# Expert rows placed batch by batch into 128-row pages in DRAM, instead of one sort after the last batch

**Trace summary.** One profiled execution on the slowest core, in us unless ns is written; L12 is line 12 of the kernel. 1 busy time (PEld: TensorE's weight loads), 2 busy tenths in 40 slices (PEclk: granted clock), 3 DMA queues, 4 the chain that ended last, 5 costly groups with the idle time before them and its releaser, 6 DMA issues.

```text
span 433.2 us, 7965 instructions
## 1 busy us (share of the span) xinstructions
PE 378.0 (87%) x2708; PEld 273.7 (63%) x2709; DVE 241.1 (56%) x609; ACT 148.2 (34%) x179; POOL 153.6 (35%) x231
## 2 busy tenths in 40 slices
PE   6999969999989999989999889924799999999970
PEld 5765548665567656467656587814467777777760
DVE  3472347855357855267854467679325465555561
ACT  2235621444542345523335502060223323233220
POOL 2052211123241132241132380152604666666652
PEclk9899999999999999899999999975669999999995
DMA  8940000000050000130000185010100111110000
GB/s 270 375 157 2 2 21 29 1 2 2 2 194 0 0 0 0 46 99 0 0 0 0 49 273 171 2 49 0 49 14 30 49 46 36 47 56 27 19 24 0
DMA packets 19140, 23.18 MB, mean 54 GB/s; under 512 B 1913, under 2 KB 16023, under 8 KB 19121
## 3 DMA queue, kind: packets, MB, share of 16 engines
q1 hardware_dynamic: 14800, 16.61, 11.6%
q0 software_dynamic: 2208, 4.21, 3.2%
q10 hardware_dynamic: 2112, 2.11, 1.4%
HBM read 19.58 MB, written 5.12 MB: 57 GB/s over the span
## 4 chain that ended last, share of the span: by engine, by line
PE 56%; DVE 17%; issue 8%; POOL 8%; ACT 6%; DMA 2%; POOLq 0%; DVEq 0%; SPq 0%; ACTq 0%
PE bank L631 10%; PE bank L718 9%; PE s_banks L703 8%; PE s_banks L951 6%; ACT at_space L486 5%; PE bank L974 5%; PE bank L773 4%; POOL at_space L349 2%; PE s_banks L748 2%; POOL out L441 2%; PE bank L962 2%; PE s_banks L956 2%; DVE mx L1159 1%; DMA tok<-x_rows,take 1%; DVE stats L1118 1%
## 5 line engine op out<-in xcount | busy, mean ns | idle before, releaser
L486 ACT ACTIVATE at_space<-s_banks 128x2048 f32<-128x2048 f32 x40 | 75.2, 1879 | 94.7 <-PE s_banks L703 94.7
L349 POOL TENSOR_SCALAR_AFFINE_SELECT at_space<-at_space 128x512 f32<-128x512 f32 (+1 forms) x56 | 38.5, 702 | 125.4 <-ACT at_space L486 125.4
L703 PE MATMUL s_banks<-qk_space 32*128 32x128 f32 (+3 forms) x512 | 45.8, 460 | 0.9 <-ACT at_space L486 0.4
L718 PE MATMUL bank<-at_space,batch_space 128*32 128x128 f32 (+3 forms) x512 | 39.5, 451 | 6.2 <-POOL at_space L349 5.9
L718 PEld LDWEIGHTS bank<-at_space,batch_space 128*32 128x32 f32 x512 | 15.5, 112 | 34.2 <-issue 20.0
L703 PEld LDWEIGHTS s_banks<-qk_space 32*128 32x128 f32 x512 | 22.3, 183 | 13.6 <-issue 5.8
L1101 DVE COPY batch_space<-bank 128x512 f32<-128x512 f32 x16 | 11.1, 692 | 35.5 <-PE bank L718 35.5
L441 POOL DMA_INDIRECT out<-tok,put x23 | 24.0, 1043 | 18.9 <-POOL put L426 18.9
L360 POOL TENSOR_TENSOR rstd<-ve,half 128x2 f32<-128x2 f32 x16 | 11.4, 713 | 48.4 <-DVE ve L1123 48.4
L550 ACT ACTIVATE tok<-s_banks 128x512 f32<-128x512 f32 x23 | 13.8, 601 | 38.5 <-PE s_banks L956 38.5
L616 PE MATMUL bank<-ident 128*128 128x128 f32 x170 | 25.2, 308 | 1.6 <-POOL ident L323 1.6
(11 more groups left out here) (209 smaller groups left out, 853.5 us busy)
## 6 DMA issues: line engine op xcount, KB each, us to landing
w_lo<-in_L_ffn_W SPq DMA_DIRECT2D x1, 4096.0 KB, 15.9
at_space<-in_L_ffn_W SPq DMA_DIRECT2D x1, 4096.0 KB, 17.7
x_rows<-xr ACTq DMA_DIRECT2D x4, 514.0 KB, 3.3
tok<-in_x SPq DMA_DIRECT2D x4, 512.0 KB, 4.6
tok<-in_ctx SPq DMA_DIRECT2D x4, 512.0 KB, 4.5
xr<-in_x SPq DMA_DIRECT2D x4, 512.0 KB, 3.7
out<-tok,put POOLq DMA_INDIRECT x23, 2.5
at_space<-in_L_attn_Wq SPq DMA_DIRECT2D x1, 256.0 KB, 3.0
```

Source lines behind the costliest of these rows:

```text
L349: ins = nc.gpsimd.affine_select(out=diag, in_=diag, compare_op=ALU.is_ge, fill=zero, base=0, pattern=[[0, diag.shape[1]], [1, P]], channel ...
L486: nc.scalar.activation(at[:, unit % 5 * STRIPS:(unit % 5 + 1) * STRIPS, :], s_space[:], ACT.Square, scale=float(F) ** -0.5).then_inc(s_tak ...
L703: last = nc.tensor.matmul(s_bank[a][:, col:col + L - j * P], k_all[rows, chunk, j * P:(j + 1) * P], q_of[parity][rows, chunk, j * P:L], st ...
L718: last = nc.tensor.matmul(av_bank[32 * a:32 * a + 32, j * P:L], v_ext[:, j, head_of(hg, a), :], at[:, unit * STRIPS + a, col:col + L - j * ...
```

**Starting point.**

| What | Value |
|---|---|
| median of 3 runs | 430.82 us (428.65 to 434.0) |
| the profiled execution: its own time, its span | 434.99 us, 433.2 us |
| mean granted TensorE clock | 0.945 |
| busy share PE, DVE, ACT, POOL | 87%, 56%, 34%, 35% |
| last 98 us (335 to 433): PE, DVE, ACT, POOL busy | 84.4, 50.6, 26.5, 57.9 us |
| stretch 290 to 300 us: PE busy, granted clock | 1.5 us, 0.50 |
| stretch 300 to 310 us and 310 to 325 us: granted clock | 0.67, 0.64 |
| W2 load (4 MB), issue to landing | 17.7 us |
| one scatter to `out`, issue to landing (median) | 2.5 us |
| one `x2_rows` store of a batch, issue to landing (median) | 3.3 us |

**Task.**

```python
x = layernorm(x + linear_attention(x, Wq, Wk, Wv, Wo))        # x is (4, 512, 256)
x = layernorm(x + cross_attention(x, ctx, WK, WV, WQ))
# the mixture of experts
logits = (x @ w_red) @ normalised(wg).T                        # (2048, 8)
gates  = softmax(logits); score = max(gates); idx = argmax(gates)
h = gelu(x @ W1[idx] + b1[idx])                                # 256 -> 512
o = (h @ W2[idx] + b2[idx]) * score                            # 512 -> 256
return layernorm(x + o)
```

**Patch.** Every batch now places its own rows. The router's one-hot matrix of a batch and the counts of the batches before (`placed_before`) give each token its rank within its expert (`rank`, on TensorE); VectorE turns ranks into row numbers of `x2_rows`, which now has 23 pages of 128 rows (`slots`), and keeps count of the pages in use and of the expert of each page (`bookkeeping`). GpSimd scatters the rows, now with the token number in column 258. The pages are filled with zeros and token number 8192 at the start, and the tail loads each page with a plain DMA from SyncE. W2 comes in four loads and is split into its parts by ScalarE and VectorE alone, earlier; W2's high part takes the place of buffers of the batch stages. The bias products run over 128 partitions, of which 126 of both operands are zero. The bias is split at the start and goes through DRAM.

```diff
-    x2_rows = nc.dram_tensor("x2_rows", (N, ROW), F32).ap()
+    x2_rows = nc.dram_tensor("x2_rows", (SORTED * P, ROW), F32).ap()
...
@@ SyncE
+            sp.dma_start(x2_rows.rearrange("(t p) c -> p t c", p=P),
+                         xr[:, 0:1, :].to_broadcast([P, SORTED, ROW])).then_inc(filled, 16)
...
+            for n in range(W2_LOADS):
+                some = slice(n * E // W2_LOADS, (n + 1) * E // W2_LOADS)
+                sp.dma_start(w2_lo[:, some].bitcast(F32), W2[some].rearrange("e (k p) c -> p e k c", p=P)).then_inc(w2_loaded[n], 16)
...
+                sp.dma_start(xg[c % XG], x2_rows[part(i * XG + c, P), :]).then_inc(fetched[c % XG], 16)
...
@@ GpSimd
+            def sorted_rows(b):
+                ready = fixed(pool, waited, b * 2 + 2)
+                for t in range(TT):
+                    if t == 0:
+                        pool.wait_ge(batch_consts, 3)
+                        pool.wait_ge(slot_ready, ready)
+                    nc.gpsimd.indirect_dma_start(
+                        out=x2_rows, out_offset=bass.IndirectOffsetOnAxis(ap=slot_i[:, t:t + 1].bitcast(U32), axis=0),
+                        in_=xr[:, t, :], in_offset=None,
+                        bounds_check=last_slot, oob_is_err=False).then_inc(rows_stored, 16)
+            def rows_free(b):
+                landed = fixed(pool, waited, (b + 1) * (16 * TT))
+                pool.wait_ge(rows_stored, landed)
+                nc.gpsimd.memset(unused[:], 0.0).then_inc(rows_sent, 1)
...
                 for n in range(2):
                     low_half(i, n)
+                sorted_rows(i)
+                rows_free(i)
...
-            for e in range(W2_POOL):
-                pool.wait_ge(w2_rounded, e + 1)
-                nc.gpsimd.tensor_tensor(w2_lo[:, e], ...)
...
-            def gather(t, buf):
-                indices(take[:, buf:buf + 1], t)
-                nc.gpsimd.indirect_dma_start(out=xg[buf], in_=x2_rows, ...)
             def scatter(t, buf):
-                indices(put[:, buf:buf + 1], t)
+                out=out_rows, out_offset=bass.IndirectOffsetOnAxis(ap=xg[buf][:, C + 1:C + 2].bitcast(U32), axis=0),
...
@@ ScalarE, after the loop
+            for e in range(3):
+                high_half_2(e)
             softmax(ROUNDS)
+            for e in range(3, E):
+                high_half_2(e)
             gates(ROUNDS)
-            for e in range(E):
-                nc.scalar.activation(w2_hi[:, e], ...)
...
@@ TensorE
+            def rank(b, bank):
+                pe.wait_ge(hot_ready, b + 1)
+                ranks = bank[:, TT * E:(2 * TT + 1) * E].rearrange("p (t e) -> p t e", e=E)
+                nc.tensor.matmul(ranks, ones[:], placed_before[:].unsqueeze(1).to_broadcast([P, TT + 1, E]), start=True, stop=False)
+                for t in range(TT):
+                    nc.tensor.matmul(ranks[:, t + 1:], ones[:], onehot[:, t:t + 1, :].to_broadcast([P, TT - t, E]), start=False, stop=False)
+                nc.tensor.matmul(ranks[:, 0:TT], earlier[:], onehot[:], start=False, stop=True).then_inc(ranked, 1)
...
                 to_rows(w_in["xv"], ctxT, [2, 3])
+                bank = logits(rows_done)
                 scores(8)
                 attend(i + 1, 2)
                 scores(9)
-                logits(rows_done)
+                rank(i, bank)
                 heads_T(i + 1, 2)
                 attend(i + 1, 3)
...
-            logits(rows_done)
-            (two count products, 16 placing products)
+            rank(ROUNDS, logits(rows_done))
...
-                nc.tensor.matmul(banks[2 + c % 2][:], ones_r, b1_halves[:, bass.ds(e * HID, HID)],
+                nc.tensor.matmul(banks[2 + c % 2][:], ones_r, bias_halves[:, bass.ds(e * BIAS, HID)],
-                nc.tensor.matmul(banks[6 + c % 2][:, 0:C], ones_r, b2_halves[:, bass.ds(e * C, C)],
+                nc.tensor.matmul(banks[6 + c % 2][:, 0:C], ones_r, bias_halves[:, bass.ds(e * BIAS + HID, C)],
...
             pe.wait_ge(w1_halved, E)
-            pe.wait_ge(bias_stacked, 64)
-            keep_clock(10)
+            pe.wait_ge(bias_back, 16)
+            pe.wait_ge(ones_ready, 1)
+            pe.wait_ge(rows_stored, 16 * TILES)
+            keep_clock(14)
             rows_T(0, 0)
...
@@ VectorE
+            def slots(b):                       # 9 steps, each waiting for the one before, on up to 128x32
+                dve.wait_ge(ranked, b + 1)
+                ...
+                nc.vector.tensor_copy(slot_i[:], gsum[:, 1]).then_inc(slot_ready, 1)
+            def bookkeeping(more=True):         # 5 to 11 more instructions, the largest 1x184
+                ...
...
                 context_v(1)
+                logits(i)
                 attend(i + 1, 2)
-                logits(i)
+                slots(i)
+                bookkeeping()
                 heads_T(2)
                 gates(i)
                 attend(i + 1, 3)
...
@@ VectorE, after the loop
+            low_halves([0])                     # behind columns(0)
             cross_scores(range(2))
+            low_halves([1])                     # before cross_scores(range(2, TT))
+            low_halves([2, 3])                  # behind rows(ROUNDS, 0)
+            low_halves([4])                     # before logits(ROUNDS)
             logits(ROUNDS)
             gates(ROUNDS)
-            (29 instructions of the sort)
+            slots(ROUNDS)
+            bookkeeping(more=False)
+            low_halves(range(5, E))
```

More of the change, by code:

```diff
@@ L54, in decoder_layer @@
     SORTED = TILES + E - 1
-    ROW = C + 1
+    ROW = C + 2
     NOWHERE = 8192
+    TO_PAGES = 1.5 * 2 ** 30
+    BIAS = HID + C
     XG = 6
@@ L89, in decoder_layer @@
         w1_lo = sb("w1_lo", [P, E, CK, HID], F32R)
-        tok = sb("tok", [P, 5, TT * C])
-        x_in, ctx_in, o_n, x1, xv = (tok[:, i, :].rearrange("p (t c) -> p t c", c=C) for i in range(5))
+        work = sb("work", [P, E * HK * C], F32R)
+        w2_hi = work[:].rearrange("p (e k c) -> p e k c", e=E, k=HK)
+        qk_space = work[:, 0:3 * CK * L].bitcast(F32).rearrange("p (i k l) -> p i k l", i=3, k=CK)
+        q_of, k_all = (qk_space[:, 0], qk_space[:, 1]), qk_space[:, 2]
+        x_res, x_in, ctx_in = (work[:, at:at + TT * C].bitcast(F32).rearrange("p (t c) -> p t c", c=C)
+                               for at in (3 * CK * L, 6 * CK * L, 7 * CK * L))
+        v_ext = work[:, 4 * CK * L:6 * CK * L].bitcast(F32).rearrange("p (t h f) -> p t h f", t=TT, h=H)
         x_halves = sb("x_halves", [P, 2, CK, L], F32R)
         xT = ctxT = (x_halves[:, 0], x_halves[:, 1])
-        qk_space = sb("qk_space", [P, 4, CK, L])
-        q_of, k_all = (qk_space[:, 0], qk_space[:, 1]), qk_space[:, 2]
+        tok = sb("tok", [P, 3 * TT * C])
+        o_n, x1, xv = (tok[:, i * TT * C:(i + 1) * TT * C].rearrange("p (t c) -> p t c", c=C) for i in range(3))
         w1_hi = sb("w1_hi", [P, E, CK, HID], F32R)
@@ L107, in batch @@
             taken[0] += size
-            assert taken[0] <= E * HK * C
+            assert taken[0] <= E * BIAS
             flat = batch_space[:, taken[0] - size:taken[0]].bitcast(F32)
             return flat.rearrange(f"p ({form}) -> p {form}", **sizes) if " " in form else flat
-        v_ext = batch("t h f", t=TT, h=H, f=32)
         qpT = batch("k l", k=CK, l=L)
@@ L134, in decoder_layer @@
         gmx = sb("gmx", [P, TT])
-        gtmp = sb("gtmp", [P, 3, TT, E])
+        gtmp = sb("gtmp", [P, 4, TT, E])
         gsum = sb("gsum", [P, 2, TT])
-        onehot = sb("onehot", [P, TILES, E], BF16)
+        onehot = sb("onehot", [P, TT, E], BF16)
+        placed_before = sb("placed_before", [P, E], BF16)
+        allotted = sb("allotted", [P, E])
+        open_page = sb("open_page", [P, E])
+        used = sb("used", [P, 1])
+        plan = sb("plan", [P, 5, E])
+        unused = sb("unused", [P, 1])
         raw = at[:, 3 * STRIPS - 2:, :].rearrange("p a l -> p (a l)")
@@ L158, in decoder_layer @@
-        ones_r = w_in["q"][0][0:2, 0, 0:P]
+        bias_raw, bias_hi = (tok[0:E, i * TT * C:i * TT * C + BIAS] for i in (1, 2))
+        bias_halves = batch_space[:, 0:E * BIAS]
+        ones_r = w_in["q"][0][:, 0, 0:P]
+        two_rows = sb("two_rows", [P, 1])
         earlier = sb("earlier", [P, P], BF16)
         ones = sb("ones", [P, P], BF16)
-        iota_s = sb("iota_s", [P, P])
-        iota_p = sb("iota_p", [P, 1])
         iota_i = batch("n", n=P).bitcast(I32)
         rev_e = sb("rev_e", [P, E])
-        tile1 = sb("tile1", [P, TILES])
@@ L168, in decoder_layer @@
[L168 to L176, removed]
@@ L186, in decoder_layer @@
-        xg = [tok[:, i, 0:ROW] for i in range(4)] + [xr[:, 2 + i, :] for i in range(2)]
+        page_at = sb("page_at", [P, SORTED])
+        weigh_e = sb("weigh_e", [P, E])
+        seg = sb("seg", [P, E])
+        slot_i = sb("slot_i", [P, TT], I32)
+        token_of = sb("token_of", [P, TT], I32)
+        tile_e = sb("tile_e", [P, SORTED], I32)
+        token = xr[:, :, C + 1:C + 2].bitcast(I32)
```

(123 more changed lines are left out.)

164 lines of the change are left out of this document (57 added, 107 removed).

**Estimate beforehand.** It took the sort's VectorE and GpSimd chain and the mostly TensorE-limited 23-tile tail as bounds. 430.8 − 6 − 6 − 3 + 4.5 + 1.5 = 421.8 us; with the bias product's likelier full 9 us, 419 us, 408 to 431 in 8 of 10 cases.

**After the run.** Run time went up by 10.6%.

The changed kernel takes 478.2 us (median of 4 runs, 476.04 to 479.76) against 429.88 us for the kernel before. By the medians that is 1.11 times as long. Ratios to the kernel before are given over the executions in the chip's faster state alone, and here the ratio is 1.106, with a 95% interval of 1.100 to 1.113. The forecast was 419 us.

A forecast was written before the change was run, and what follows sets the result against it.

The forecast's parts named there:

- Without index copies and gathers GpSimd no longer limits some of the first and the last tiles: Tail: with index copies and gathers gone, GpSimd stops limiting some first and last tiles, saving 3 us.
- Bias products over 128 partitions save 0.3 to 0.5 us per tile: Tail, TensorE: full-height bias products flow like their neighbours, saving 7 to 11 us over 23 tiles, 70% likely; 6 booked.
- A round loses 1.5 us to added VectorE instructions: Round's end: about twenty added VectorE steps plus existing work need about 7 us where 5.7 are free; 4.5 us over three rounds.
- W2's low parts cost 1.5 us in the fourth batch: Last batch: making W2's low halves on VectorE between that batch's steps costs about 1.5 us.
- The sort's end saves 6 us: Last one-hot matrix to first tile's transpose: 23.3 us, of which 17.3 remain after the change, saving 6 us.
- The strongest other side, 437 us: Rounds and tail: GpSimd's wait for rows and VectorE's chain delay rounds 5 us each, bias product stays slow; 437 us.

**Why the prediction was wrong.**

The main cause of the 48 us is one wait in the tail. The new scatter reads its token numbers from the page buffer itself, so a plain load waits until the scatter of six tiles earlier has landed. TensorE stood 29.3 us for page loads in ten waits, and its clock fell with it: 0.89 in this tail, 0.96 with the wait gone, where its products took 89.5 us instead of 101.5. The two together make 41.3 us, by which the tail then became shorter. With the token numbers copied aside and nothing else changed, the kernel took 436.95 us instead of 478.2, and the tail 103.0 us instead of 144.4. The rest of what was lost lies in the three rounds (19.8 us) and the fourth batch (8.0 us).

Point by point:

- *"Without index copies and gathers GpSimd no longer limits some of the first and the last tiles: 3 us."* This step failed: it booked the relief and put the new way of refilling a page buffer at nothing. I took work off GpSimd and did not ask what now sets a buffer free. Before, a buffer was refilled as soon as the residual had read it; after, a 2.5 us landing and a 2.0 us load stood in the loop from one tile to another two tiles on, and that loop took 11 to 14 us. The tail became 16.6 us longer. With the early refill and the bias products over 2 partitions, TensorE's work per tile was as before (4.53 us) and the tail took 117.7 us, 10.1 us less than before. Of these, 6.7 us lie in the first three tiles, where TensorE's granted clock was 0.56 before and 1.00 then; the prediction had no term for that. The other 3.4 us are what is left for GpSimd's relief, against the 3 us booked; that is an estimate, as no run changed GpSimd's part alone. In the changed kernel the page waits hid both.
- *Bias products over 128 partitions save 0.3 to 0.5 us per tile, 70% likely.* The mechanism was right and the size too small: 0.71 us per tile, 14.7 us over the tail, seen by changing only their height once the buffers came free early. The missed part lies in the products and transposes next to them. In the changed kernel as it was, TensorE waited for pages, so none of this reached the end. The Trainium skill's page "TensorEngine Tiling (Array Packing)", section "Key Properties", says that changing the tiling mode drains TensorE. The uneven distances on both sides of the 2-partition product (0.33 and 0.42 us against 0.22) would agree with it if such a product counts as another mode, but no run here shows that, or tells a drain from another cause.
- *A round loses 1.5 us to added VectorE instructions.* Measured: 6.6 us a round. With GpSimd's W1 subtractions cut to 4 of 512 columns, 4.3 us of it went and 2.3 us stayed. The 4.3 us are the missing term: four bookkeeping instructions started while GpSimd ran four subtractions of 1.27 us, and took 1.1 to 1.4 us each instead of 0.2 to 0.4. The 2.3 us are not the booked term, and that they lie near its 1.5 us is luck: in that run VectorE had its added steps done and stood 0.46 us for TensorE. By the traces they are TensorE's. The change moves the router's product (1.8 us) out of a stretch in which TensorE waits for GpSimd's masks anyway, so that the wait there grew from 0.98 to 2.62 us, and the 32 products behind it took 3.74 us at a granted clock of 0.68 instead of 2.36 us at 1.00. The prediction had neither; no run put the product back. Had these products kept their speed, VectorE's steps would have been last by about 0.9 us, an estimate from the same rows. The Trainium skill's page "SBUF — State Buffer", section "Who interferes with whom", says that a VectorE instruction with two SBUF inputs contends with a GpSimd instruction that reads SBUF. The trace agrees, and shows that the VectorE instruction stood for all of the other: VectorE's four ended at 191.32, 192.73, 193.88 and 195.29 us, each within 0.2 us after one of GpSimd's.
- *W2's low parts cost 1.5 us in the fourth batch.* The batch became 8.0 us longer: 5.5 us up to its first norm and 2.5 us behind it. The trace shows the first norm waiting for GpSimd, which stood until the rows had landed (277.8 us) and then subtracted for 4.9 us. With GpSimd's wait for the landing taken out and these subtractions put behind the norm, the fourth batch shrank by 1.2 us only: the norm came 4.3 us sooner, but the subtractions then ran beside VectorE's norm (2.74 us instead of 0.73 for one pair of instructions) and W2's low part (2.28 instead of 1.13). How the 8.0 us divide between GpSimd's wait, its subtractions and W2's low parts stays open.
- *The sort's end saves 6 us.* It saved 1.8 to 3.0 us. The prediction measured 23.3 us from the last one-hot matrix to what is the second tile's transpose. To the second tile the way took 20.3 us in the changed kernel; to the first it took 19.4 us, against 21.2 before and 17.3 forecast. The row that the forecast did not have is one scatter of the four: it took 3.75 us instead of 0.97 on GpSimd while VectorE subtracted W2's low parts, in all six traces of kernels with the change, though none left the subtractions out to test it. The 14 clock-keeping products filled 5.9 us as booked, at a granted clock of 0.54. That bought more than was booked: the tail began at 1.00 behind them. Before, ten such products were followed by two waits for gathered pages (1.63 and 0.99 us), and the clock stood at 0.50 up to 320.9 us.
- *The strongest other side, 437 us:* it named delayed rounds with slow bias products. The rounds were indeed delayed by 6.6 us each where it said 5, but that alone is 20 us of the 48, and of its two reasons GpSimd's wait for the rows had no part: with that wait taken out the rounds took 208.3 us instead of 207.5. The wait for pages in the tail wasn't in it.

**What to carry to other kernels.**

When a buffer ring gets a new reader, ask which instruction is now the last to read a slot and how long its landing takes; count the tiles between that and the refill, not only the number of buffers. A few bytes copied aside can free a whole buffer. And an added VectorE instruction is to be priced by what GpSimd runs at that moment: here a 1x184 operation cost 1.37 us beside a long GpSimd subtraction, and 0.34 us without it. A product moved out of a stretch in which its engine waits anyway is no longer free: the router's product cost 1.8 us a round in its new place.

**What the runs showed of the hardware.**

- A product over 2 partitions between products over 128 cost 0.35 us of TensorE's time beyond a full-height one (0.71 us per tile for two), although it carries 126 partitions less.
- VectorE's 128x8 and 1x184 instructions waited for GpSimd's subtractions: 1.1 to 1.4 us instead of 0.2 to 0.4 us once these were cut short. In the other direction, an indirect scatter's instruction on GpSimd took 3.75 us instead of 0.97 beside VectorE's 128x1024 subtractions, which no run left out.
- TensorE's granted clock at the tail's start went with what the engine did just before. It was 1.00 behind 14 unused products without a gap (5.9 us), and 0.50 for 13.4 us where two waits of 1.63 and 0.99 us followed ten of them.
- A tail bound by page buffers came out at 144 to 153 us for the same work, and at 103.0 us twice once TensorE set its pace. In such a state a gain elsewhere can vanish. Cutting GpSimd's W1 subtractions short took 12.8 us off the rounds and only 5.3 us off the kernel; with the page buffers refilled early it took 11.3 us off the rounds and 11.0 us off the kernel.
